# Reordering the first phase and the round boundaries of an eight-stage transformer kernel, joining two sets of experts, and 400 unread products in two waits of TensorE

## The chip, the cores and the metric

The kernel runs on one core of one Trainium2 chip. Its engines are TensorE (PE for products, PEld for loading weights), VectorE (DVE), ScalarE (ACT), GpSimd (POOL) and SyncE (SP, which issues DMAs). Each runs its own list of instructions in order; semaphores order the engines among themselves. The metric is the device time in microseconds (us), the median of several executions; before the change it was 2450.24 us (2449.69 to 2452.5 in 3 runs).

## The reference

The input is 32 sequences of 256 tokens with 128 features. Six sublayers follow each other, each with a layer norm ahead of it:

```python
x = x + 0.5 * quantised_product(ln(x), rhs)      # int8 rounding of rows, 128x128
x = x + graph_attention(ln(x))                   # Nystrom attention of sequence 0 (pseudo-inverse,
                                                 # 6 iterations), 16384 edges summed, a softmax
                                                 # over them scales every sequence's values
x = x + 0.5 * quantised_product(ln(x), rhs)
x = x + 0.5 * experts(ln(x))                     # top 2 of 8 experts per token, 128 -> 688 -> 128
x = x + attention(ln(x))                         # 16 heads of 8 over the batch
x = x + 0.5 * experts(ln(x))
```

## The kernel before

The 8192 tokens are eight groups of 1024 (`NG` = 8), and all activations stay on chip in `X`. The order of every engine is written out by hand.

**First phase** (`first_dve`, `first_act`, `first_pe`, once per group). It does the first quantised product of the group. DVE finds the scale and rounds (`q_dve`: quant, turned, scaled 0, scaled 1), POOL makes the integers (L446), PE turns them (L455) and multiplies in two halves (L465), DVE scales the halves (L431) and adds them to `X` (L438). The second half shares a PSUM bank with the first, so PE waits until DVE has read the first half (`q_half`). Then come the statistics of the next norm (L332 to L347 on DVE, a root on ACT at L356, the rows on ACT at L362) and the segment means (L489). In between lie 16 edge steps: DVE and ACT build one-hot tiles `EV` and `ER` (L1719, L1717 on DVE; for ten of sixteen steps ACT makes `ER` by a square L1730 and a relu L1734), PE multiplies them (L1446, four records per step). `LULL` puts 14 products of zeros per group (L1441) ahead of steps 1, 2, 8 and 10. `early_pe` and `early_act` do a piece of the later graph attention in groups 1 to 5 (for example L1393 and the copy L1406), `bands_pe` another in group 7 (L1357, L1359).

**Pseudo-inverse** (`b_pe`, `b_act`, `b_dve`), ends with the softmax weights `alpha`.

**Rounds** (`Round`, i = -2 to 10). A round pipelines different sublayers of different groups: attention of one group in 64 slots (`attend_*`), then up to two sets of experts (`experts_*`), each 8 experts of 3 slots. Light work is put at slots "beside" these (`Beside.put`). Rounds -2 and -1 have no attention, round -1 has the first experts of group 0, round 0 those of group 1, round 1 the attention of group 0 and the experts of group 2. Each engine walks the rounds in turn. A call of `experts_*` keeps two experts in flight and empties at its end: the results of the last two experts are turned back (L886), copied (L819) and stored (L821). The rows of a group are scattered to the experts by 16 indirect DMAs of POOL (L726) and gathered from them by 16 more (L743), which wait until all eight stores have landed. In round 0 the norm that follows the gather is placed at slots 8 to 10, on ACT (root L356) and DVE.

`ones_pool` sets the padding of the attention operands: 16 memsets (`operands`, L2342 and L2343) and 8 small ones (`rest`). POOL does them after `alpha`, ahead of the first scatter; SP waits for them (`a_ones`) before it loads keys in round 0.

Of the kernel before, what the change touches and what calls it, by code (L numbers as in the profile page):

```python
# [91 lines left out]
def build(nc, ins, out):  # L92
    ctx = ExitStack()
    with ctx:
# [157 lines left out]
        apart = [ar.take((SEQ,)) for _ in range(2)]  # L252
# [153 lines left out]

        def q_dve(dve, n, g, l, rows, where):
            tmp, side, qT, qI = where
            ch = Chain(dve, S["q_ch"], n * Q_CH)

            def quant():
                dve.wait_ge(S["ln_xn"], TG * (l + 1))
                ch.link(dve.tensor_reduce(amax, rows[:, :, :], AX.X, ALU.max, apply_absolute_value=True))
                ch.link(dve.tensor_scalar(qscale, amax, 1e-12, 1.0 / QMAX, ALU.max, ALU.mult))
                ch.link(dve.reciprocal(qinv, qscale))
                for t in range(TG):
                    dve.tensor_scalar(tmp[:, t, :], rows[:, t, :], qinv[:, t:t + 1], MAGIC, ALU.mult,
                                      ALU.add).then_inc(S["q_t"], 1)
                if where is ROUND_Q:
                    dve.wait_ge(S["q_t"], TG * (n + 1))  # L420
                    dve.tensor_scalar(qI, tmp, MAGIC, QMAX, ALU.subtract, ALU.min).then_inc(S["q_int"], 1)

            def turned():
                dve.wait_ge(S["q_tr"], n + 1)
                dve.tensor_scalar(qT, side.bitcast(BF16), -QMAX, None, ALU.max).then_inc(S["q_qT"], 1)

            def scaled(h):
                dve.wait_ge(S["q_mm"], 2 * n + h + 1)
                for t in range(HT):
                    u = h * HT + t  # L430
                    ch.step(dve.scalar_tensor_tensor(tmp[:, u, :], side_tiles(side)[:, t, :], qscale[:, u:u + 1],  # L431
                                                     RS[:, :], ALU.mult, ALU.mult))
                ch.wait()
# [14 lines left out]
        def q_pe(pe, n, where):  # L448
            _, side, qT, qI = where

            def turn():
                pe.wait_ge(S["q_int"], n + 1)
                yb = side.bitcast(BF16)
                for t in range(TG):
                    mm = pe.transpose(yb[:, t * P:(t + 1) * P], qI[:, t, :], identb[:, :])  # L455
                mm.then_inc(S["q_tr"], 1)

            def product(h):
                if h == 0:
                    pe.wait_ge(S["q_qT"], n + 1)  # L460
                else:
                    pe.wait_ge(S["q_half"], n + 1)
                for t in range(HT):
                    u = h * HT + t
                    mm = pe.matmul(side[:, t * P:(t + 1) * P], qT[:, u * P:(u + 1) * P], qrhs[:, :],  # L465
                                   start=True, stop=True)
                mm.then_inc(S["q_mm"], 1)

            return turn, lambda: product(0), lambda: product(1)
# [646 lines left out]
        def attend_act(act, n, beside, stored=None):  # L1116
# [18 lines left out]
            for i in range(NS):  # L1135
# [290 lines left out]
        LULL = {1: 2, 2: 2, 8: 6, 10: 4}  # L1426
# [295 lines left out]
        def edges_act(act, g, lo, hi):  # L1722

            for j in range(lo, hi):
                if j not in TAKEN:
                    continue
                q, n = j % DEEP, ones_made(g, j)
                if n > 2:
                    act.wait_ge(S["ed_a"], n - 2)
                act.activation(apart[n % 2], iota, ACT.Square,  # L1730
                               bias=nerf[:, bass.ds(EG * g + j, 1)]).then_inc(S["ed_sq"], 1)
                act.wait_ge(S["ed_mm"], EG * g + j + 1)
                act.wait_ge(S["ed_sq"], n)
                act.activation(ER[:, q, :], apart[n % 2], ACT.Relu, bias=one_c[:, 0:1],  # L1734
                               scale=-1.0).then_inc(S["ed_a"], 1)
# [220 lines left out]

        def rounds(eng, one):
# [23 lines left out]
        def round_dve(dve):  # L1981
# [62 lines left out]
            def one(R):  # L2044
                n = R.g(-1) if R.has(-1) else None
# [6 lines left out]
                if R.i == -1:  # L2052
                    b.put(*zip((12, 13, 39, 46), started.pop()))
# [6 lines left out]
                if r1_beside(R) == "attention":  # L2060
                    b.put(*r1(R))
                attend_dve(dve, n, ch, b)

                if R.i in FILL:
                    experts_dve(dve, R.after().heavy("m0", 0), fill(R))
                    return
# [5 lines left out]
                if R.has(2):  # L2072
                    ge = R.g(2)
                    le = [lambda: None] * 3 if ge == 0 else ln_dve(dve, L_MAIN + R.norm("e", 2), ge)
# [3 lines left out]
                    b.put((0, le[0]), (1, le[1]), (2, le[2]), (9, ee[0]), (10, ee[1]), (12, ee[2]), (13, ee[3]),  # L2078
                          (13, lambda: hold(dve, S["x_done"], NG + R.update("e", 2) + 1)),
                          (13, lq_[0]), (14, lq_[1]), (15, lq_[2]), (18, qq[0]), (20, qq[1]), (21, qq[2]), (22, qq[3]))  # L2080
# [29 lines left out]
        def round_act(act):  # L2110
# [57 lines left out]
            def one(R):  # L2168
                b = Beside()
# [7 lines left out]
                n = R.g(-1) if R.has(-1) else None  # L2177
                if opening(R):
# [3 lines left out]
                if R.i in FILL:  # L2182
                    experts_act(act, [(0, R.after().heavy("m0", 0), fill(R))], R.g(1))
# [20 lines left out]
                if R.has(2):  # L2204
# [3 lines left out]
                    if ge > 0:  # L2208
                        le = ln_act(act, L_MAIN + R.norm("e", 2), ge, xn2)
                        te = e_turn_act(act, ge)  # L2210
                        b.put((1, le[0]), *zip((3, 3, 4, 4), le[1:]), (5, te[0]), (6, te[1]))
                    if R.has(0):
                        b.put((6, lambda: hold(act, S["m_cmb"], R.run(SUMS, "c0") + 1)))
                    b.put((10, ee[0]), (11, ee[1]), (11, ee[2]), (15, lq_[0]),
                          (16, lambda: act.wait_ge(S["e_fin"], ge + 1)), *zip((16, 16, 17, 17), lq_[1:]))
                    if R.i == FIRST:
                        b.put(*((20, part) for part in ln_act(act, L_MAIN + R.norm("e", 3), 1, xn2)))
                if R.i == 1:
                    experts_act(act, [(0, R.after().heavy("m0", 0), b)], R.g(1))
# [6 lines left out]
                experts_act(act, [(1, R.heavy("m1", -2), b), (0, N.heavy("m0", 0), heavy(N))], R.g(1))  # L2226

            rounds(act, one)

        def round_pe(pe):  # L2230
# [46 lines left out]
            def one(R):  # L2277
                n = R.g(-1) if R.has(-1) else None
# [16 lines left out]
                if R.i in FILL:  # L2295
                    experts_pe(pe, [(0, R.after().heavy("m0", 0), fill(R))], R.g(1))
# [24 lines left out]
                if R.i == 1:  # L2321
                    experts_pe(pe, [(0, R.after().heavy("m0", 0), b)], R.g(1))
# [4 lines left out]
                experts_pe(pe, [(1, R.heavy("m1", -2), b), (0, N.heavy("m0", 0), heavy(N))], R.g(1))  # L2327
# [3 lines left out]
        ONES = 4 * DEPTH + 2 * 4  # L2331

        def ones_pool(pool):

            ch = Chain(pool, S["a_ones"], 0)

            def operands():
                pool.wait_ge(S["alpha"], 1)
                for k in range(DEPTH):
                    for tile in (KA[k].rearrange("p g t -> p (g t)"), QA[k]):  # L2340
                        f = tile.bitcast(F32)
                        ch.link(pool.memset(f[32:64, :], 0.0))  # L2342
                        ch.link(pool.memset(f[64:P, :], 0.0))  # L2343

            def rest():
                for k in range(2):
# [8 lines left out]
        def round_pool(pool):  # L2355
            def one(R):
# [31 lines left out]
                if R.i == FIRST:  # L2388
                    operands, rest = ones_pool(pool)
                    operands()  # L2390
# [3 lines left out]
                if R.has(1):  # L2394
# [3 lines left out]
                    if n1 is None:  # L2398
                        s0[1]()
                if R.i == 0:  # L2400
# [11 lines left out]
        def round_sp(sp):  # L2412
            def one(R):
                w, n1 = R.g(1), R.heavy("m1", -2)
# [18 lines left out]
                if R.i in (-1, 0, 1):  # L2433
# [3 lines left out]
                    else:  # L2437
                        experts_open_sp(sp, 0, N.g(0), n0, 0, w)
                    experts_sp(sp, 0, n0, b, 0, w)
                    if R.i == 0:  # L2440
                        sp.wait_ge(S["a_ones"], ONES)
# [142 lines left out]
        def _(act):  # L2584
# [16 lines left out]
            def first_act(g):  # L2601
# [9 lines left out]
                ll = ln_act(act, ln2(g), g)  # L2611
                edges_act(act, g, 2, 8)
                early_act(act, g)
# [19 lines left out]
        def _(dve):  # L2633
# [26 lines left out]
            def first_dve(g):  # L2660
# [26 lines left out]
                edges_dve(dve, g, 8, 10)  # L2687
                l2[2]()
                edges_dve(dve, g, 10, 16)
# [10 lines left out]
        def _(pe):  # L2700
# [13 lines left out]
            def first_pe(g):  # L2714
                qq = q_pe(pe, g, FIRST_Q)
                edges_pe(pe, g, 0, 1)
# [4 lines left out]
                edges_pe(pe, g, 1, 3)  # L2721
# [4 lines left out]
                edges_pe(pe, g, 3, 5)  # L2726
                if isinstance(g, int) and g == NG - 1:
                    bands_pe(pe)
                qq[2]()
# [30 lines left out]
```

## Time and profile before

| | |
|---|---|
| median of 3 runs | 2450.24 us |
| the profiled execution | 2459.05 us |
| its span, first to last instruction | 2457.2 us |
| PE, DVE, ACT, POOL busy | 82%, 57%, 49%, 26% of the span |
| mean granted clock of TensorE | 0.932 of full speed |

A record has a start and a duration in us. In brackets stands how long the engine had been idle before it and whose work it was then waiting for. The granted clock is 1.00 at 2.4 GHz and 0.50 at 1.2 GHz. Matmul records overlap, so a run of them is shorter than the sum of its records.

### The profile page before, as it was taken

The page shows a single profiled execution, that of the slowest core. Times are in us where ns is not written, and L with a number is a line of the kernel's source. Part 1 is how long each engine was busy: PE and PEld are TensorE (multiplying, and loading weights), DVE is VectorE, ACT ScalarE, POOL GpSimd, SP SyncE. Part 2 cuts the span into 40 slices and gives each one's busy share as a digit, 9 for nine tenths or more (in the row PEclk, how much of TensorE's full clock was granted, in tenths as well). Part 3 has the DMA queues.
Part 4 walks back from the last instruction along what each step waited for, and adds up shares of the span by engine and source line. Part 5 has one row for each costly group of instructions (what it writes and reads, how often), then busy time and mean ns, then how long its engine had stood idle before and what let it go on. Part 6 is the DMA issues. An engine that isn't in the chain of part 4 may idle for free.

```text
span 2457.2 us, 38274 instructions
## 1 busy us (share of the span) xinstructions
PE 2027.2 (82%) x13466; PEld 1601.4 (65%) x13466; DVE 1398.3 (57%) x3917; ACT 1204.0 (49%) x2574; POOL 647.6 (26%) x664
## 2 busy tenths in 40 slices
PE   3877872588788788998899899989998999789884
PEld 2666552476557556876787678667866876666763
DVE  4776626453556675566656665756584365355522
ACT  3665313444446456555645654665464546245421
POOL 3111003323130133234223332332243133022052
PEclk9899875799899999999999999999999999899987
DMA  7100000112211322322132213223222312312121
GB/s 237 50 1 1 2 0 0 32 43 63 59 46 43 74 53 62 86 56 57 57 92 63 67 50 80 70 57 72 65 63 65 90 52 65 84 41 56 37 64 47
DMA packets 228943, 141.24 MB, mean 57 GB/s; under 512 B 116489, under 2 KB 206732, under 8 KB 228754
## 3 DMA queue, kind: packets, MB, share of 16 engines
q1 hardware_dynamic: 174320, 85.60, 14.3%
q0 software_dynamic: 16960, 34.74, 4.9%
q10 hardware_dynamic: 37474, 18.46, 2.7%
q8 instruction: 109, 1.79, 0.3%
q14 instruction: 80, 0.66, 0.1%
HBM read 82.48 MB, written 57.16 MB: 57 GB/s over the span
## 4 chain that ended last, share of the span: by engine, by line
PE 53%; DVE 21%; ACT 13%; issue 6%; DMA 4%; POOL 2%; SPq 2%; ACTq 0%; POOLq 0%; DVEq 0%
PE PS L908 15%; PE PS L876 9%; PE PS L1207 4%; PE PS L1170 3%; PE PS L1188 3%; PE PS L1193 3%; DVE AR L1085 2%; ACT AR L362 2%; PE PS L1446 2%; ACT AR L1141 2%; DVE xnT L1269 2%; DVE small L332 2%; DVE AR L795 2%; PE PS L911 2%; ACT xn L362 1%
## 5 line engine op out<-in xcount | busy, mean ns | idle before, releaser
L908 PE MATMUL PS<-AR,W 128*128 128x256 f32 x2560 | 637.6, 396 | 31.4 <-DVE AR L795 16.2
L795 DVE TENSOR_TENSOR AR<-AR,PS 128x512 f32<-128x512 f32 (+1 forms) x384 | 228.6, 597 | 616.4 <-ACT AR L837 496.2
L908 PEld LDWEIGHTS PS<-AR,W 128*128 128x128 f32 x2560 | 486.5, 199 | 99.7 <-DVE AR L797 18.5
L837 ACT ACTIVATE AR<-PS 128x512 f32<-128x512 f32 (+1 forms) x384 | 200.9, 525 | 540.4 <-PE PS L908 415.2
L1141 ACT ACTIVATE AR<-PS 128x512 f32<-128x512 f32 x512 | 303.6, 600 | 227.8 <-PE PS L1193 222.4
L1085 DVE TENSOR_REDUCE AR<-PS 128x2 f32<-128x512 f32 x512 | 335.1, 688 | 134.1 <-PE PS L1170 130.1
L876 PE MATMUL PS<-AR,WO 128*128 128x256 f32 (+1 forms) x1536 | 356.9, 382 | 0.0
L876 PEld LDWEIGHTS PS<-AR,WO 128*128 128x128 f32 (+1 forms) x1536 | 295.0, 193 | 42.5
L1170 PE MATMUL PS<-AR 128*128 128x256 bf16 x1024 | 202.4, 284 | 42.1 <-DVE AR L1085 26.0
L743 POOL DMA_INDIRECT AR<-YE,gidx1c x128 | 129.0, 1008 | 381.8 <-issue 278.8
L743 POOL DMA_INDIRECT AR<-YE,gidx x128 | 128.6, 1005 | 346.8 <-ACT AR L1141 303.3
L1188 PE MATMUL PS<-AR 128*128 128x256 bf16 x1024 | 202.5, 280 | 13.6 <-ACT AR L1141 11.4
L1193 PE MATMUL PS<-AR,pick 128*128 128x256 bf16 x1024 | 198.6, 276 | 0.0
L726 POOL DMA_INDIRECT XE<-AR,sidx x128 | 130.8, 1022 | 256.3 <-DVE AR L795 128.3
L726 POOL DMA_INDIRECT XE<-xn,sidx x128 | 125.5, 981 | 211.5 <-ACT AR L1141 119.7
L1446 PE MATMUL PS<-AR 128*128 128x256 f32 x512 | 135.8, 416 | 52.1 <-ACT AR L1734 51.9
L1170 PEld LDWEIGHTS PS<-AR 128*128 128x128 bf16 x1024 | 99.2, 118 | 102.0 <-DVE AR L1085 51.8
L1446 PEld LDWEIGHTS PS<-AR 128*128 128x128 f32 x512 | 102.2, 208 | 74.6 <-DVE AR L1719 27.1
L1207 PE MATMUL PS<-AR 128*32 128x256 f32 x2048 | 140.0, 392 | 8.1 <-ACT AR L1141 8.1
L1188 PEld LDWEIGHTS PS<-AR 128*128 128x128 bf16 x1024 | 102.6, 117 | 49.8 <-ACT AR L1141 43.0
L362 ACT ACTIVATE AR<-X,small 128x128 f32<-128x128 f32 x248 | 102.4, 489 | 18.3 <-DVE small L347 17.5
L1193 PEld LDWEIGHTS PS<-AR,pick 128*128 128x128 bf16 x1024 | 101.7, 99 | 7.4
(357 smaller groups left out, 2717.7 us busy)
## 6 DMA issues: line engine op xcount, KB each, us to landing
AR<-XE SPq DMA_DIRECT2D x128, 128.0 KB, 2.2
YE<-AR ACTq DMA_DIRECT2D x128, 128.0 KB
AR<-QD SPq DMA_DIRECT2D x384, 32.0 KB
QD<-AR SPq DMA_DIRECT2D x8, 768.0 KB, 5.2
AR<-KD SPq DMA_DIRECT2D x64, 96.0 KB
W<-in_L_ffn_w_kernel_dram SPq DMA_DIRECT2D x2, 2560.0 KB, 13.4
OD<-AR SPq DMA_DIRECT2D x128, 36.0 KB
X<-in_L_attn_dense_dram SPq DMA_DIRECT2D x8, 512.0 KB, 4.2
```

The source lines that it names most:

```text
L726: pool.indirect_dma_start(rows_of(p, g), bass.IndirectOffsetOnAxis(ap=sidx[tab][:, k, t:t + 1], axis=0), rows[:, t, :], None, bounds_check ...
L743: pool.indirect_dma_start(yg[:, k, t, :], None, results_of(p, g), bass.IndirectOffsetOnAxis(ap=at[:, k, t:t + 1], axis=0), bounds_check=E ...
L795: ins = dve.tensor_tensor(hf[:, cols], gl[i % 2][:, cols], H[:, 2 * (i % 2) + 1, cols], ALU.mult)
L876: mm = pe.matmul(Y[:, 0, 0:CAP], WO[rows, e, b, :], hid[e % 2][rows, b, :], start=(b == 0), stop=(b == HBLK - 1))
L908: mm = pe.matmul(H[:, b0, b * CAP:(b + 1) * CAP], w0[:, e, hb * P:(hb + 1) * P], xeT[e % 2], start=True, stop=True)
L1085: dve.tensor_reduce(mx[c % 2][:, :, b], score_bank(c, b).rearrange("p (h q) -> p h q", h=2), AX.X, ALU.max).then_inc(S["a_mx"], 1)
L1141: act.activation(EX[:, li, :], H[:, 2 + i % 2, :], ACT.Exp, scale=A_SCALE).then_inc(S["a_ex"], 1)
L1170: mm = pe.matmul(score_bank(c, b)[:, h * 256:(h + 1) * 256], keys(c, P, h, b), queries(c, b), start=True, stop=True)
L1188: pe.matmul(o[:, h * 256:(h + 1) * 256], keys(c, P, h, b), queries(c, b), start=(h == 0), stop=False, skip_group_check=True)
L1193: mm = pe.matmul(o.rearrange("p (h q t) -> p q h t", h=2, q=2)[:, q], pick[:, q * PB + b:q * PB + b + 1].broadcast_to([P, P]), MP[c % 2].r ...
L1207: mm = pe.matmul(Y[32 * j:32 * j + 32, 0, r * 256:(r + 1) * 256], VA[c % 2][:, 4 * r + j, h, :], EX[:, 4 * r + j, h * 256:(h + 1) * 256], ...
L1446: mm = pe.matmul(H[:, u, 0:SEQ], ER[:, q, u * P:(u + 1) * P], EV[:, q, :], start=False, stop=False)
```

## The change

1. **First phase.** PE does the means first, then edge step 0, the turn, step 1, both half products, the early piece, and steps 2 to 15; the second half product of this phase goes to another bank (`product_bank`) and waits for nothing on DVE. DVE takes "turned" before edge steps 2 to 4, then both scalings and the update of `X`, and does steps 5 to 15 after it. ACT makes the early copy before steps 2 to 7 and issues each square one step ahead, with three buffers. `LULL` shrinks from 14 to 8 products per group.
2. **Padding.** `operands` (16 memsets) moves on POOL behind the scatter of group 0 in round -1, with a semaphore of its own (`a_zero`) for SP; `rest` stays.
3. **Rounds -2 and -1.** The quantisation moves from slot 18 to 19, behind the statistics of the next norm, and the steps after it one slot later; the update of `X` with the encoded rows of group 1 moves from slot 39 to 46, behind the routing of group 0.
4. **Rounds -1 and 0** are one call of `experts_*` on PE, ACT and DVE, so the pipeline does not empty between the two sets; SP's loads count on from 8. POOL and SP keep round 0. The slots beside round 0's experts are as they were.
5. **Rounds 1 to 5.** The statistics of the edge norm move from experts' slots 0 and 1 to attention slots 58 and 61, its root on ACT from slot 1 to the end of the attention, just ahead of the last copy of sums; the scale moves from slot 2 to 1.
6. **Products.** `keep_busy` issues 200 products of `identb` with `onesb`, 128x128 in bf16, into a bank that nobody reads, in round -2 ahead of the turn of group 0, and 200 in round -1 ahead of the turn of group 1.

```diff
-        apart = [ar.take((SEQ,)) for _ in range(2)]
+        apart = [ar.take((SEQ,)) for _ in range(3)]
+        def product_bank(where, h):
+            return PS[:, 0, :] if where is FIRST_Q and h == 1 else where[1]
...
-                else:
+                elif where is ROUND_Q:
                     pe.wait_ge(S["q_half"], n + 1)
...
+            beside(NS)
             if n is not None:
                 out(NC - 1, 3)
...
-        LULL = {1: 2, 2: 2, 8: 6, 10: 4}
+        LULL = {2: 2, 8: 4, 10: 2}
...
+            for j in mine[:1]:
+                square(j)
+            for j, follows in zip(mine, mine[1:] + [None]):
+                n = ones_made(g, j)
+                if follows is not None:
+                    square(follows)
                 act.wait_ge(S["ed_mm"], EG * g + j + 1)
                 act.wait_ge(S["ed_sq"], n)
...
-                    b.put(*zip((12, 13, 39, 46), started.pop()))
+                    b.put(*zip((12, 13, 46, 46), started.pop()))
+                if R.i > 0 and R.has(2):
+                    le = ln_dve(dve, L_MAIN + R.norm("e", 2), R.g(2))
+                    b.put((58, le[0]), (61, le[1]))
...
-                          (13, lq_[0]), (14, lq_[1]), (15, lq_[2]), (18, qq[0]), (20, qq[1]), (21, qq[2]), (22, qq[3]))
+                          (13, lq_[0]), (14, lq_[1]), (17, lq_[2]), (19, qq[0]), (21, qq[1]), (22, qq[2]), (23, qq[3]))
...
+                if R.i > 0 and R.has(2):
+                    le = ln_act(act, L_MAIN + R.norm("e", 2), R.g(2), xn2)
+                    b.put((NS, le[0]))
...
-                if R.i in FILL:
-                    experts_act(act, [(0, R.after().heavy("m0", 0), fill(R))], R.g(1))
+                if R.i == -1:
+                    experts_act(act, [(0, N.after().heavy("m0", 0), fill(N)) for N in (R, R.after())], run_of(R))
...
+        def keep_busy(pe, k):
+            for _ in range(k):
+                pe.matmul(H[:, 3, 0:P], identb[:, :], onesb[:, :], start=True, stop=True)
...
-                    b.put(*((0, part) for part in q_pe(pe, NG + 1, ROUND_Q)))
+                    b.put((0, lambda: keep_busy(pe, 200)), *((0, part) for part in q_pe(pe, NG + 1, ROUND_Q)))
...
+                    if R.i == FIRST:
+                        b.put((20, lambda: keep_busy(pe, 200)))
...
+                    if R.i == -1:
+                        operands()
...
-                        sp.wait_ge(S["a_ones"], ONES)
+                        sp.wait_ge(S["a_zero"], ZEROS)
...
-                edges_dve(dve, g, 2, 6)
                 qq[1]()
-                edges_dve(dve, g, 6, 7)
+                edges_dve(dve, g, 2, 5)
                 qq[2]()
-                edges_dve(dve, g, 7, 8)
                 qq[3]()
...
-                edges_dve(dve, g, 8, 10)
+                edges_dve(dve, g, 5, 7)
                 l2[2]()
-                edges_dve(dve, g, 10, 16)
+                edges_dve(dve, g, 7, 16)
...
+                edges_pe(pe, g, 0, 1)
                 qq[0]()
+                edges_pe(pe, g, 1, 2)
                 qq[1]()
+                qq[2]()
```

## Rows read from the trace of the kernel before

**Rows 1.** Windows: stretch, length, busy us (records) per engine, granted clock, DMA share, GB/s.

```profile
51.67:249.91 198.24, 157.99 (x841) 128.41 (x840) 140.52 (x503) 113.76 (x262) 29.02 (x9) 0.93 0.11 31
240.06:246.86 6.80, 6.80 (x33) 5.42 (x33) 0.01 (x1) 0.00 (x0) 0.00 (x0) 0.84 0.00 0
372.60:396.60 24.00, 0.02 (x1) 0.00 (x0) 16.96 (x44) 8.01 (x17) 13.93 (x17) 0.50 0.00 0
396.60:425.20 28.60, 14.54 (x66) 11.54 (x66) 16.92 (x65) 13.50 (x29) 7.51 (x13) 0.50 0.00 1
425.20:444.80 19.60, 0.01 (x1) 0.00 (x0) 13.26 (x52) 4.77 (x10) 10.77 (x11) 0.50 0.11 34
```

**Rows 2.** Timeline, DVE, first phase: start, duration, engine, line, what, [idle before <-releaser].

```profile
162.21 1.22 DVE L438 TENSOR_TENSOR X<-X,tmp 128x1024 f32<-128x1024 f32 x1
```

**Rows 3.** Timeline, POOL, the same group of the first phase.

```profile
174.11 3.62 POOL L446 TENSOR_SCALAR xnT<-tmp 128x1024 bf16<-128x1024 f32 x1 [24.46 <-DVE tmp L417]
```

**Rows 4.** Timeline, ACT, the same group of the first phase.

```profile
178.31 3.18 ACT L362 ACTIVATE AR<-X,small 128x128 f32<-128x128 f32 x8 [0.73 <-DVE small L347]
...
181.40 0.49 ACT L1730 ACTIVATE AR<-AR 128x256 f32<-128x256 f32 x1
...
181.99 0.51 ACT L1734 ACTIVATE AR<-AR,one_c 128x256 f32<-128x256 f32 x1
...
187.33 1.01 ACT L1406 COPY AR<-PS 128x1024 f32<-128x1024 f32 x1 [1.83 <-PE PS L1393]
```

**Rows 5.** Timeline, PE, the same group of the first phase.

```profile
171.67 5.42 PE L1446 MATMUL PS<-AR 128*128 128x256 f32 x24 [1.80 <-ACT AR L1734]
...
178.66 1.85 PE L489 MATMUL PS<-AR,xn 128*128 128x16 f32 x16
...
183.58 0.61 PE L455 MATMUL PS<-identb,xnT 128*128 128x128 bf16 x8
...
185.21 2.00 PE L1393 MATMUL PS<-wv,AR 128*128 128x128 f32 x16
```

**Rows 6.** Timeline, DVE, second quantised product of groups 0 and 1.

```profile
391.12 3.96 DVE L417 TENSOR_SCALAR AR<-AR,small 128x128 f32<-128x128 f32 x8
...
403.19 1.22 DVE L438 TENSOR_TENSOR X<-X,AR 128x1024 f32<-128x1024 f32 x1
...
442.38 1.66 DVE L417 TENSOR_SCALAR AR<-AR,small 128x128 f32<-128x128 f32 x8
...
450.33 1.23 DVE L438 TENSOR_TENSOR X<-X,AR 128x1024 f32<-128x1024 f32 x1
```

**Rows 7.** Timeline, PE, the same stretch, to the first expert.

```profile
396.67 1.01 PE L455 MATMUL PS<-identb,AR 128*128 128x128 bf16 x8 [24.05 <-DVE AR L421]
...
444.82 1.03 PE L455 MATMUL PS<-identb,AR 128*128 128x128 bf16 x8 [19.61 <-DVE AR L421]
...
455.78 0.69 PE L867 MATMUL PS<-ident,AR 128*128 128x128 f32 x2 [6.65 <-DMA AR<-XE]
```

**Rows 8.** Timeline, PE, from the first set of experts into the second.

```profile
541.36 2.75 PE L876 MATMUL PS<-AR,WO 128*128 128x256 f32 x12
...
562.69 0.38 PE L867 MATMUL PS<-ident,AR 128*128 128x128 f32 x2
...
570.48 0.38 PE L867 MATMUL PS<-ident,AR 128*128 128x128 f32 x2
...
580.77 0.66 PE L886 MATMUL PS<-ident,AR 128*128 128x128 f32 x2 [6.45 <-ACT AR L815]
```

**Rows 9.** Timeline, ACT, the same stretch.

```profile
548.94 0.36 ACTq L821 DMA_DIRECT2D YE<-AR  x1
...
577.92 0.30 ACT L356 ACTIVATE small<-small,epsc 128x8 f32<-128x8 f32 x1 [6.96 <-DVE small L342]
```

**Rows 10.** Timeline, POOL, the same stretch.

```profile
551.70 1.05 POOL L743 DMA_INDIRECT AR<-YE,gidx  x1 [25.79 <-DMA YE<-AR]
```

**Rows 11.** Timeline, PE, where the attention of group 2 gives way to experts.

```profile
1172.05 5.38 PE L908 MATMUL PS<-AR,W 128*128 128x256 f32 x16 [2.85 <-DVE AR L795]
```

More of the change, by code:

```diff
@@ L430, in scaled @@
                     u = h * HT + t
-                    ch.step(dve.scalar_tensor_tensor(tmp[:, u, :], side_tiles(side)[:, t, :], qscale[:, u:u + 1],
-                                                     RS[:, :], ALU.mult, ALU.mult))
-                ch.wait()
+                    ch.step(dve.scalar_tensor_tensor(tmp[:, u, :], side_tiles(product_bank(where, h))[:, t, :],
+                                                     qscale[:, u:u + 1], RS[:, :], ALU.mult, ALU.mult))
+                if h == 1 or where is ROUND_Q:
+                    ch.wait()
                 if h == 0:
@@ L1722, in edges_act, with square @@
         def edges_act(act, g, lo, hi):
[L1724 to L1730, printed above, removed]
-                               bias=nerf[:, bass.ds(EG * g + j, 1)]).then_inc(S["ed_sq"], 1)
+            mine = [j for j in range(lo, hi) if j in TAKEN]
+            def square(j):
+                n = ones_made(g, j)
+                if n > 3:
+                    act.wait_ge(S["ed_a"], n - 3)
+                act.activation(apart[n % 3], iota, ACT.Square,
+                               bias=nerf[:, bass.ds(EG * g + j, 1)]).then_inc(S["ed_sq"], 1)
+            for j in mine[:1]:
+                square(j)
+            for j, follows in zip(mine, mine[1:] + [None]):
+                n = ones_made(g, j)
+                if follows is not None:
+                    square(follows)
                 act.wait_ge(S["ed_mm"], EG * g + j + 1)
                 act.wait_ge(S["ed_sq"], n)
-                act.activation(ER[:, q, :], apart[n % 2], ACT.Relu, bias=one_c[:, 0:1],
+                act.activation(ER[:, j % DEEP, :], apart[n % 3], ACT.Relu, bias=one_c[:, 0:1],
                                scale=-1.0).then_inc(S["ed_a"], 1)
@@ L2061, in one @@
                     b.put(*r1(R))
+                if R.i > 0 and R.has(2):
+                    le = ln_dve(dve, L_MAIN + R.norm("e", 2), R.g(2))
+                    b.put((58, le[0]), (61, le[1]))
                 attend_dve(dve, n, ch, b)
-                if R.i in FILL:
-                    experts_dve(dve, R.after().heavy("m0", 0), fill(R))
+                if R.i == -1:
+                    for N in (R, R.after()):
+                        experts_dve(dve, N.after().heavy("m0", 0), fill(N))
                     return
@@ L2168, in one @@
             def one(R):
+                if R.i == 0:
+                    return
                 b = Beside()
@@ L2208, in one @@
                     if ge > 0:
[L2209 removed]
                         te = e_turn_act(act, ge)
[L2211 removed]
+                        b.put(*zip((3, 3, 4, 4), le[1:]), (5, te[0]), (6, te[1]))
                     if R.has(0):
                         b.put((6, lambda: hold(act, S["m_cmb"], R.run(SUMS, "c0") + 1)))
[L2214 to L2215 removed]
+                    b.put((10, ee[0]), (11, ee[1]), (11, ee[2]), (16, lq_[0]),
+                          (17, lambda: act.wait_ge(S["e_fin"], ge + 1)), *zip((17, 17, 18, 18), lq_[1:]))
                     if R.i == FIRST:
@@ L2218, in one @@
                 if R.i == 1:
-                    experts_act(act, [(0, R.after().heavy("m0", 0), b)], R.g(1))
+                    experts_act(act, [(0, R.after().heavy("m0", 0), b)], run_of(R))
                     return
@@ L2294, in one @@
                     pe.wait_ge(S["a_osb"], 4 * NC * (n + 1))
-                if R.i in FILL:
-                    experts_pe(pe, [(0, R.after().heavy("m0", 0), fill(R))], R.g(1))
+                if R.i == -1:
+                    experts_pe(pe, [(0, N.after().heavy("m0", 0), fill(N)) for N in (R, R.after())], run_of(R))
                     return
@@ L2321, in one @@
                 if R.i == 1:
-                    experts_pe(pe, [(0, R.after().heavy("m0", 0), b)], R.g(1))
+                    experts_pe(pe, [(0, R.after().heavy("m0", 0), b)], run_of(R))
                     return
@@ L2355, in round_pool @@
         def round_pool(pool):
+            operands, rest = ones_pool(pool)
             def one(R):
```

45 lines of the change are left out of this document (25 added, 20 removed).

## The prediction

> **What bounds the kernel now.** I read the windows first, then the timelines of single engines in the stretches that the change touches. No engine is full for long; each stretch has its own chain, so each edit is priced in its stretch and the results are added.
>
> In the first phase the window from the end of group 0's update of X to that of group 7's lasts 198.24 us, 28.3 per group, while DVE is busy 140.52 / 7 = 20.1 us per group and PE 157.99 / 7 = 22.6 [rows 1]. So neither engine sets the 28.3: waits between them do. In group 4 the update that precedes it ends at 163.43 [rows 2], POOL takes the rounded rows at 174.11 and is done at 177.73 [rows 3], yet PE turns them only at 183.58 [rows 5]. In between PE stands in its own list behind edge step 2, whose relu ACT issues at 181.99 behind eight rows of a norm [rows 4]. That is 5.8 us of waiting per group for an order, not for data.
>
> Between the pseudo-inverse and the first expert PE has two long waits, 24.0 us and 19.6 us, with the clock at 1.2 GHz, and the work between them, 14.54 us busy, runs at 1.2 GHz too [rows 1]. The reader is to see that these waits end with DVE (rounding) and with the scatter's DMA [rows 7], not with PE.
>
> **The change part by part.** All differences are made in the profiled execution, whose own time is 2459.05 us (span 2457.2); the median is 8.81 lower, so the difference is then taken from the median, 2450.24.
>
> *First phase.* In the new order PE turns the rows right after step 0. The loop that then closes on PE, from step 2 of one group to step 2 of the next, is: 14 edge steps at 5.42 / 6 = 0.90, 12.6; the means, 1.85; steps 0 and 1, 1.8; the turn, 0.61, and as much for the eight half products; the early piece, 2.0 [rows 5]; then ACT's copy, 1.01, a square and a relu, 0.49 and 0.51 [rows 4], with 0.3 of semaphore delay, 2.3. The six zero products that remain in the loop (eight per group, two of them ahead of step 2) are at most 0.22 each, the price of one of a step's four passes; I take 0.9 for all. Sum 22.7 us. The second loop goes through rounding: from the update's end to POOL's end 177.73 - 163.43 = 14.3 [rows 2, 3], 0.4 more because four more DVE steps now lie ahead of the rounding, then from the turn to the end of the update, for which the round version of group 1 gives 444.82 to 451.56, 6.7, at the lower clock and with the wait between the halves [rows 6, 7]. Sum 21.4. The two are so close that the larger holds, and DVE's 20.1 lies below both. PE's 22.6 busy at a mean clock of 0.93, less six zero products and with the 2.3 of waiting for ACT, gives 24.3 as the upper end. I take 23.3 for groups 1 to 5 and 22.2 for 6 and 7, which have no early piece: 5 x 23.3 + 2 x 22.2 = 161, against 198.24, a gain of 37. Ends: 157 (all loops at full clock) and 175 (25 per group, if the edge rings of eight tiles add a wait per group).
>
> Group 0 gains about 3, an estimate of half of one later group. The bands of group 7 hold PE 6.8 us [rows 1] ahead of the second half product now; in the new order they come after it, so they leave the 198.24 and lengthen the tail behind the last update; DVE and ACT work beside them there, so I put 3 on the tail, between 0 and 6.8. First phase together: -37, between -25 and -43.
>
> *Padding, quantisation.* In group 0 the rounding and the making of integers take 396.67 - 391.12 = 5.55 us, in group 1 444.82 - 442.38 = 2.44; the eight roundings alone take 3.96 against 1.66 [rows 6, 7]. Only group 0 has POOL's memsets beside it. With those moved behind the scatter, 3.1 us go, and 0.4 more from a short scale ahead of it. The statistics that DVE does between turn and half product go into DVE's wait for ACT's rows: from the turn to the end of the update it is 7.74 us in group 0, 6.74 in group 1 [rows 6, 7], so 1.0 goes. The update of group 1 leaves the routing of group 0 (as long as the update of X in [rows 6], 1.2 us; I put half of it beside PE's counts): 0.5. POOL's scatter, and with it the first expert at 455.78 [rows 7], comes 5 us earlier. Between 3.5 and 7. The 16 memsets then stand behind the scatter; POOL's next work there is 30 us away and SP's wait for them comes a whole set of experts later, so they cost nothing. If POOL were late there, the second scatter would be late by as much.
>
> *Rounds -1 and 0 joined.* Here the trace speaks against the change. The second layer of expert 6 begins at 541.36 [rows 8]; then the pipeline empties, the last store is issued at 548.94 [rows 9], the gather starts at 551.70 [rows 10], and ACT's root behind it, at slot 9 of the next set, ends its wait at 577.92 [rows 9]. ACT and DVE wait there in order, the gelu of slot 9 stands behind, and PE idles 6.45 us until 580.77 [rows 8]. When the sets are joined, a store follows two experts later, each 570.48 - 562.69 = 7.79 us [rows 8]: 541.36 + 15.6 + 1.4 (from that point to the store of an expert) = 558.4. The gather starts 9.5 us later, and the root too, as its slot is unchanged. What is saved by not emptying, about 3 us of PE, only lets PE arrive earlier at the same wait. All that follows in round 0 hangs on that root. Cost +9.5, between +6 and +12; nothing below zero, since the eighth store can't come sooner in the longer pipeline.
>
> *Rounds 1 to 5.* At each start of experts ACT loads a table for the root between the first two gelus and PE stands 2.85 us at slot 1 [rows 11]; five rounds show it, 2.65 to 2.85 us each, the one of rows 11 the typical one. With root and statistics in the attention, whose last slots leave DVE free, the wait goes; ACT's last copy of sums now stands behind the root, whose 0.30 [rows 9] is the cost. I take -2.6 per round, -13 in all, between -8 and -18. The scale at slot 1 and the later rounding add no wait that I find: what they are ahead of is due a set of experts later.
>
> *Products.* Eight 128x128 products take 0.61 us at 2.4 GHz and 1.01 at 1.2 [rows 5, 7], so 200 take between 10 and 25 us, depending on how soon the clock rises; I take 14, nearest to the faster row. The first 200 then end about 6 us ahead of the turn, which itself comes 4.5 earlier than 396.67; the second 200 end as long ahead of theirs. What does PE do after such a gap? After 6.45 us of idleness two transposes take 0.66 instead of 0.38 [rows 8]: the clock has fallen. So the chain behind the products meets the low clock again, and I price them at 0, between -6 (the 14.54 us of [rows 1] at 0.61 / 1.01 of their time) and +5.7 (the first 200 at 1.2 GHz throughout, 25 us, ending after the turn could start).
>
> A rule speaks against this part. The Trainium skill, "TensorE: Matmul & The Clock Gate", section "HAM oscillation - how this bites in real kernels", describes bursts of products separated by waits, of which every burst starts cold again. By it the 400 products buy nothing unless they last up to the work that they are to speed; the row of 0.66 us agrees.
>
> **Sum:** -37 - 5 + 9.5 - 13 + 0 = -45.5; 2450.24 - 45.5 = 2405 us.
>
> **The rivals.** (a) *The products carry the clock* through to the first experts: -6 more, 2399. For it: they fill most of both waits. Against it: the transposes after 6.45 us. Chance 0.08.
> (b) *The joined experts cost nothing*, because ACT reaches slot 9 late anyway: 9.5 less, 2395. Against it: ACT stood there 6.96 us [rows 9]. Chance 0.12.
> (c) *The first phase gains half*, because ACT's relu of step 2, behind the early copy, or the ring of eight tiles adds 2.5 us per group: 18 more, 2423. For it: every loop above is tight. Chance 0.16.
> (d) *The clock falls in the first phase* with the fewer zero products, and the kernel ends slower. PE's part of the loop, 20.4, costs 1.01 / 0.61 = 1.66 times as much at 1.2 GHz, so a group takes 22.7 + 13.5 f for a share f at the lower clock. The rest of the change is worth -8.5; it ends slower from 29.5 us per group, f = 0.5. At f = 0.75 it is 32.8, 7 x 4.5 = 31 more than now, about 2473. Against it: f is about 0.14 now [rows 1], and the longest waits of PE become shorter. Chance 0.04.
>
> **How the numbers follow.** Forecast as summed, 0.60. The range 2386 to 2428 takes in (a), (b), (c) and most of the bounds: the ends of the first phase alone reach 2399 to 2417, those of the joined experts and of rounds 1 to 5 add about 5 each way, and the pseudo-inverse, which has its own clock history, 3. Left out is (d) and the case that two terms fail together. Within 0.2% (5 us, about what a measurement of this kernel can tell from no change) lies next to nothing, 0.02; slower 0.04; faster 0.94.
>
> **What would show it.** Right: updates of X 22 to 24.5 us apart in groups 1 to 7, the turn following POOL at once; eight roundings of group 0 near 1.7 us; the first gather starting some 20 us after the second layer of expert 6 begins (10.3 now, [rows 8, 10]), and PE idle for over 14 us at slot 9 of round 0; no wait of 2.85 us at the starts of rounds 1 to 5; a clock back at 1.2 GHz when group 0 is turned. Wrong: updates still 26 us or more apart; no longer wait at that slot; transposes between the two waits at half their time.

## The result, and the profile after

The changed kernel takes 2452.39 us (median), the kernel before 2447.86; the ratio is 1.0023 (95% interval 1.0012 to 1.0033). It is slower by 0.2%, where 2405 us was forecast, with 0.94 on faster. The profiled execution of the changed kernel took 2448.46 us (span 2446.7), that of before 2459.05, so the two traces lie 10.6 us apart in the other direction; what follows goes by stretches of the traces, and the totals by medians.

Up to round 0 the forecast holds, but for the pseudo-inverse, which it put at no change. The timeline of DVE after, the updates of `X` in the first phase (groups 0, 3, 4, 7), answers to [rows 2]:

```profile
45.48 1.23 DVE L442 TENSOR_TENSOR X<-X,tmp 128x1024 f32<-128x1024 f32 x1
...
117.00 1.22 DVE L442 TENSOR_TENSOR X<-X,tmp 128x1024 f32<-128x1024 f32 x1
140.44 1.23 DVE L442 TENSOR_TENSOR X<-X,tmp 128x1024 f32<-128x1024 f32 x1
...
209.86 1.22 DVE L442 TENSOR_TENSOR X<-X,tmp 128x1024 f32<-128x1024 f32 x1
```

The windows of after (columns as in [rows 1]): from the end of group 0's update to that of group 7's, then the pseudo-inverse, then from its last product to the first expert:

```profile
46.71:211.08 164.37, 144.05 (x779) 120.29 (x779) 138.49 (x503) 107.88 (x262) 29.71 (x9) 0.94 0.17 49
256.97:328.34 71.37, 54.21 (x329) 39.56 (x329) 28.28 (x65) 12.15 (x30) 0.35 (x1) 0.86 0.00 1
328.34:408.56 80.22, 45.70 (x487) 40.95 (x487) 51.60 (x184) 26.46 (x57) 25.88 (x33) 0.67 0.05 17
```

The last two of these stretches in the windows of before:

```profile
293.83:370.58 76.75, 59.59 (x329) 42.35 (x329) 28.28 (x65) 12.17 (x30) 0.35 (x1) 0.78 0.00 1
370.58:455.78 85.20, 18.84 (x86) 14.12 (x86) 54.67 (x184) 26.57 (x57) 38.28 (x45) 0.50 0.05 15
```

The first phase shrinks from 198.24 us [rows 1] to 164.37, the pseudo-inverse from 76.75 to 71.37 with the same 329 products at a higher mean clock (0.86 against 0.78), the rest from 85.20 to 80.22. The timeline of PE after shows the two sets of products, the turns of groups 0 and 1 and the first expert, as in [rows 7]:

```profile
330.31 13.59 PE L2259 MATMUL PS<-onesb,identb 128*128 128x128 bf16 x200
350.92 1.03 PE L459 MATMUL PS<-identb,AR 128*128 128x128 bf16 x8 [7.03 <-DVE AR L424]
...
378.25 13.53 PE L2259 MATMUL PS<-onesb,identb 128*128 128x128 bf16 x200
398.83 1.03 PE L459 MATMUL PS<-identb,AR 128*128 128x128 bf16 x8 [7.05 <-DVE AR L424]
...
408.56 0.69 PE L871 MATMUL PS<-ident,AR 128*128 128x128 f32 x2 [5.41 <-DMA AR<-XE]
```

The first expert starts at 408.56 and not at 455.78 [rows 7]: 47.2 us are won. The products end 7 us ahead of each turn, and the turn again takes 1.03 us, at 1.2 GHz. Then the lead shrinks. PE after, at the seam of the joined experts, as in [rows 8]; then POOL and ACT, as in [rows 9, 10]:

```profile
492.42 2.76 PE L880 MATMUL PS<-AR,WO 128*128 128x256 f32 x12
...
527.72 3.78 PE L912 MATMUL PS<-AR,W 128*128 128x256 f32 x8 [7.24 <-DVE AR L801]
542.93 0.66 PE L890 MATMUL PS<-ident,AR 128*128 128x128 f32 x2 [11.44 <-ACT AR L819]
...
513.97 1.05 POOL L747 DMA_INDIRECT AR<-YE,gidx  x1 [36.14 <-DMA YE<-AR]
...
540.09 0.30 ACT L356 ACTIVATE small<-small,epsc 128x8 f32<-128x8 f32 x1 [21.24 <-DVE small L342]
```

The gather starts 21.6 us behind the second layer of expert 6 (10.3 before), ACT's root waits 21.24 us in place of 6.96, PE stands 7.24 and 11.44 us. Where PE resumes, 542.93 stands against 580.77: 37.8 us are left of the lead. From there it shrinks in rounds 1 to 5, where nothing was expected to be lost: at the turns of these rounds it is 38.8, 30.3, 21.3, 13.0 and 4.4 us. The view of waits gives what PE waited for, the total in us, the number of waits and the longest. After, for DVE's rounding and for its scaled half product:

```profile
PE PS L459 <- DVE AR L424: 31.7, 8, 7.1
...
PE PS L469 <- DVEq L439: 15.1, 7, 2.5
```

The same wait in the view of before stands at four turns, two of them those of [rows 7]:

```profile
PE PS L455 <- DVE AR L421: 44.4, 4, 24.1
```

The turns of rounds 1 to 5 after wait 3.46, 2.58, 3.73, 3.73 and 3.73 us. In round 3, PE and then DVE after:

```profile
1207.69 1.03 PE L459 MATMUL PS<-identb,AR 128*128 128x128 bf16 x8 [3.73 <-DVE AR L424]
1208.52 2.02 PE L912 MATMUL PS<-AR,W 128*128 128x256 f32 x4
...
1219.17 0.61 PE L469 MATMUL PS<-qrhs,AR 128*128 128x128 bf16 x4 [2.50 <-DVEq L439]
1219.57 3.41 PE L912 MATMUL PS<-AR,W 128*128 128x256 f32 x8
...
1202.95 0.69 DVE L799 TENSOR_TENSOR AR<-AR,PS 128x512 f32<-128x512 f32 x1 [3.25 <-ACT AR L841]
1203.56 1.21 DVE L416 TENSOR_REDUCE small<-AR 128x8 f32<-128x1024 f32 x1
...
1206.94 0.69 DVE L424 TENSOR_SCALAR AR<-AR 128x1024 bf16<-128x1024 f32 x1
1207.55 1.22 DVE L985 TENSOR_TENSOR xn<-tmp,AR 128x1024 f32<-128x1024 f32 x1
...
1210.67 0.68 DVE L799 TENSOR_TENSOR AR<-AR,PS 128x512 f32<-128x512 f32 x1
```

And before, the same round, PE and then DVE:

```profile
1228.52 0.38 PE L886 MATMUL PS<-ident,AR 128*128 128x128 f32 x2
1229.02 0.62 PE L455 MATMUL PS<-identb,AR 128*128 128x128 bf16 x8
1229.73 1.13 PE L908 MATMUL PS<-AR,W 128*128 128x256 f32 x4
...
1228.27 0.69 DVE L421 TENSOR_SCALAR AR<-AR 128x1024 bf16<-128x1024 f32 x1
1228.99 0.69 DVE L795 TENSOR_TENSOR AR<-AR,PS 128x512 f32<-128x512 f32 x1
1229.59 1.22 DVE L981 TENSOR_TENSOR xn<-tmp,AR 128x1024 f32<-128x1024 f32 x1
```

Before, the rounding ended at 1228.96 and the turn began 0.06 us later, at 1229.02. The view shows no wait there, but there was nothing to spare: PE was done with its previous products at 1228.90, just ahead of the rounding. The change moves DVE's scale and rounding to the next slot (18 to 19) in round -2 and in rounds 1 to 5 alike, as they share these lines, and leaves PE's turn at slot 20. The work that followed behind the wait ran at 1.2 GHz (four products in 2.02 us, not 1.13). From turn to turn the round takes 1447.85 - 1207.69 = 240.2 us, 231.9 before (1460.89 - 1229.02).

### The profile page after: what moved, and what is told of

It reads as the page before. It is cut to its first block and busy times, and to the rows that moved or that the text cites. A ratio compares the mean times of both kernels' runs of the same rounds, so it can differ in the third digit from the quotient of the medians.

```text
span 2446.7 us, 38969 instructions
## 1 busy us (share of the span) xinstructions
PE 2040.2 (83%) x13818; PEld 1620.9 (66%) x13818; DVE 1391.7 (57%) x3917; ACT 1190.1 (49%) x2569; POOL 647.1 (26%) x664
```

## The experiments

**The slots put back.** The changed kernel with DVE's and ACT's slots of the quantised product as before the change, in round -2 too; all else as changed.

```diff
-  (13, lq_[0]), (14, lq_[1]), (17, lq_[2]), (19, qq[0]), (21, qq[1]), (22, qq[2]), (23, qq[3]))
+  (13, lq_[0]), (14, lq_[1]), (15, lq_[2]), (18, qq[0]), (20, qq[1]), (21, qq[2]), (22, qq[3]))
-  (16, lq_[0]), (17, lambda: act.wait_ge(S["e_fin"], ge + 1)), *zip((17, 17, 18, 18), lq_[1:])
+  (15, lq_[0]), (16, lambda: act.wait_ge(S["e_fin"], ge + 1)), *zip((16, 16, 17, 17), lq_[1:])
```

> The changed kernel with one thing undone: in rounds 1 to 5 the norm ahead of the quantised product, and the scaling, rounding and update behind it, go back to the slots that DVE and ACT had for them before, while PE's slots, the norm in the attention, the joined experts, the 400 products and the first phase stay as changed. Theory (late rounding): PE's slots for the turn and the two half products were never moved, so with the rounding one slot later PE stands at them. In the changed kernel the turns of rounds 1 to 5 wait 3.46, 2.58, 3.73, 3.73 and 3.73 us, the second half products 2.50 more, and the round from turn to turn is 8.6 us longer than before. With the slots back these waits go, and the 2.85 us that the norm's move takes away at the start of the experts stays gone: 5 x (8.6 + 2.6) = 56 less than the changed kernel's 2452, about 2396 (2388 to 2406). Rival (the norm in the attention, or the clock after it, costs the rounds their time): the waits at the turns go but others take their place, 2440 to 2455.

2410.25 us, ratio to before 0.9858 (0.9831 to 0.9884): 42 us less than the changed kernel, so the cause is found, but not the 56 expected. (In round -2 the slots put back cost about 1 us: group 0 takes 7.85 us from its turn to the end of its update, and 6.74 in the changed kernel.) The timeline of PE in round 3 of this kernel: the turn, and the work behind it, without a wait and at 2.4 GHz:

```profile
1187.47 0.62 PE L459 MATMUL PS<-identb,AR 128*128 128x128 bf16 x8
1188.18 1.13 PE L912 MATMUL PS<-AR,W 128*128 128x256 f32 x4
```

The missing 14 us are those of the norm's move: the round is 232.0 us long, as before. A later run prices that move alone.

**The late slots alone.** The kernel before with only the edit above, reversed.

> The kernel before with one part of the change alone: DVE's and ACT's slots for the norm, scaling, rounding and update of the quantised product in rounds 1 to 5 one slot later, PE's as they were. Late rounding: five turns of PE wait about 3.5 us each, the clock falls behind the waits, 8 us per round, 40 in all: 2448 + 40 = 2488 (2478 to 2496). Rival (it is the move of the other norm): within 5 us of 2448.

2498.89 us, ratio 1.021 (1.0174 to 1.0246), 49 us slower, where about 40 was expected. Its timeline of PE in round 3:

```profile
1250.34 1.04 PE L455 MATMUL PS<-identb,AR 128*128 128x128 bf16 x8 [3.73 <-DVE AR L421]
```

The same 3.73 us stand at four of its five turns (3.18 at the other). One slot on two engines costs the kernel before about as much as it costs the changed one. DVE's slot and ACT's were not moved one without the other.

**Without the products**, and **the sets apart again**, each alone (the first diff shows round -1, round -2 loses its set likewise; the second shows DVE, and ACT, PE and SP follow it):

```diff
-  b.put((0, lambda: keep_busy(pe, 200)), *((0, part) for part in q_pe(pe, NG + 1, ROUND_Q)))
+  b.put(*((0, part) for part in q_pe(pe, NG + 1, ROUND_Q)))
```

```diff
-  if R.i == -1:
-      for N in (R, R.after()):
-          experts_dve(dve, N.after().heavy("m0", 0), fill(N))
+  if R.i in FILL:
+      experts_dve(dve, R.after().heavy("m0", 0), fill(R))
```

> The changed kernel without the 400 unread products. Priced at nothing: they last 13.59 and 13.53 us, then PE waits 7.03 and 7.05 us more and the turn behind takes 1.03 us, as slow as before. So 2452, plus or minus 3. Rival (they carry the clock into the transposes, the router and the first experts): 4 to 8 us slower than the changed kernel, 2456 to 2460. Other rival (the power they draw or their place in the queue costs): 2 to 5 us faster.

> The changed kernel with the experts of rounds -1 and 0 apart again, as before the change. Theory (joining delays the first gather): from the quantised turn of round 0 to the point where PE resumes at slot 9 it took 49.65 us before (531.12 to 580.77) and 60.92 after (482.01 to 542.93), so apart it is 9 to 11 us faster: 2452 - 10 = 2442 (2439 to 2445), and the gather starts some 10 us after the second layer of expert 6 begins. Rival (ACT and DVE are late at slot 9 anyway, or later waits take the gain up): within 3 us of 2452.

Without the products 2456.65 us, ratio 1.0035 (1.0016 to 1.0054), which overlaps the changed kernel's interval; the median lies in the rival's range (2456 to 2460), and not within 3 us of 2452, so a gain of a few us by the products stays possible. With the sets apart 2443.25 us, ratio 0.9978 (0.9958 to 0.9998): 9 us less, as expected; the two intervals don't overlap. The timelines of POOL and PE with the sets apart: the gather starts 10.7 us earlier than in the changed kernel, PE waits 6.50 us and resumes 10.5 us earlier.

```profile
503.28 1.05 POOL L747 DMA_INDIRECT AR<-YE,gidx  x1 [24.42 <-DMA YE<-AR]
...
532.41 0.66 PE L890 MATMUL PS<-ident,AR 128*128 128x128 f32 x2 [6.50 <-ACT AR L819]
```

**The norm back too.** The slots back, and the edge norm of rounds 1 to 5 back from the attention; the diff shows DVE, and ACT's root goes from the end of the attention to slot 1.

```diff
-  b.put((58, le[0]), (61, le[1]))
-  b.put((1, le[2]))
+  b.put((0, le[0]), (1, le[1]), (2, le[2]))
```

> As the run with the rounding back in its old slots (2410 us, 42 less than the changed kernel), and the other norm too goes back from the attention to the first slots of the experts, so that rounds 1 to 5 are as they were before the change. It prices the norm's move alone. Theory (no gain): with the rounding back the rounds were 232.0 us from turn to turn, against 231.9 before, although the wait of 2.85 us at the start of the experts had gone; the shorter start (65.5 us from the last output of the attention to the turn, 67.8 before) was given back where the attention met 1.5 us of lower clock that it had not met before. So 2410, within 4. Rival (the prediction's term): the norm's move is worth 13 us and its undoing gives 2423.

2411.74 us, ratio 0.986 (0.9829 to 0.989), against 2410.25, ratio 0.9858: the move is worth nothing that can be seen, and not 13 us. With the move the stretch from the last output of the attention to the turn is 65.5 us (1121.99 to 1187.47) and was 67.8 before (1161.26 to 1229.02), so the wait of [rows 11] is gone and 2.3 us are gained there. Part of that comes back in the attention. The windows over the same work, from a router's products (16 of 128x8) to PE's next wait, before and then with the slots back:

```profile
1346.30:1364.90 18.60, 18.20 (x204) 13.52 (x204) 14.97 (x44) 10.28 (x22) 9.44 (x10) 1.00 0.30 78
```

```profile
1304.80:1324.90 20.10, 19.75 (x204) 13.85 (x204) 15.06 (x44) 10.23 (x22) 9.28 (x10) 0.92 0.28 73
```

The same 204 products take 1.5 us more, at a clock of 0.92, with PE hardly idle; the low stretch that followed the wait at the start of the experts now lies elsewhere in the round. In round 4 it lies at the start of the experts (a clock of 0.72 from 1354 to 1360), in round 5 behind a wait of 2.07 us (0.57 from 1608 to 1612). That the gain is given back is measured; that the clock takes it is read from these rows and was not tried by itself.

**PE's slots moved along** instead of DVE's moved back, and then with the attention's split of the queries (`afront_dve`) out of DVE's slot 19 as well (the second diff):

```diff
-  b.put((20, qq[0]), (21, qq[1]), (22, qq[2]))
+  b.put((21, qq[0]), (22, qq[1]), (23, qq[2]))
```

```diff
-  at = (0, 0, 0, 1, 7) if turned_last(R) else (3, 3, 3, 6, 15 if R.r is None and R.i == 1 else 19)
+  at = (0, 0, 0, 1, 7) if turned_last(R) else (3, 3, 3, 6, 15 if R.r is None and R.i == 1 else 21)
```

> The changed kernel, with PE's turn and two half products of rounds 1 to 5 one slot later (21, 22, 23 in place of 20, 21, 22), and DVE and ACT left at their later slots. Theory (it is the order between the engines, not the later slot itself): as good as the rounding in its old slots, 2410 within 5. Rival (what follows the update one slot later is late as well, or the last slots are too full): half of the 42 us stays, 2425 to 2440.

> As the run with PE's turn one slot later (2430 us), and DVE's three steps that split the attention's queries in two parts at slot 21 and no longer at slot 19. In that run the turn no longer waits, but behind it PE waits 2.96 us for DVE's gating multiply of the next layer: DVE has the scaling and rounding (4 us) and the split (3 us) both at slot 19, where before the change they stood at 18 and 19 with a multiply in between. Theory (one slot too full): the 2.96 us and the clock behind them go, 2410 to 2415. Rival (the later update itself is late for something): stays at 2425 to 2432.

2429.97 us, ratio 0.9934 (0.9916 to 0.9952), and 2434.17, ratio 0.9946 (0.9928 to 0.9965): each wins back only about half of the 42 us, so neither the order between the engines alone nor one full slot explains them. PE and DVE of the first, where the wait is now one for the multiply that the next layer needs, behind rounding and split in one slot:

```profile
1201.48 3.15 PE L912 MATMUL PS<-AR,W 128*128 128x256 f32 x8 [2.96 <-DVE AR L799]
...
1196.92 0.69 DVE L424 TENSOR_SCALAR AR<-AR 128x1024 bf16<-128x1024 f32 x1
1197.53 1.22 DVE L985 TENSOR_TENSOR xn<-tmp,AR 128x1024 f32<-128x1024 f32 x1
...
1200.66 1.01 DVE L799 TENSOR_TENSOR AR<-AR,PS 128x512 f32<-128x512 f32 x2
```

PE of the second: that wait has gone, and the second half product waits instead.

```profile
1203.79 0.40 PE L469 MATMUL PS<-qrhs,AR 128*128 128x128 bf16 x4 [2.15 <-DVEq L439]
```

In both places tried, this work one slot later on DVE makes PE wait, for the one product or for the other.

**More products**: the slots back, and 310 in place of each 200.

> The rounding back in its old slots (2410), and 310 products in place of each 200. The second 110 take 0.055 us each in the faster rows, 6.1 us in all, so the products then end about 1 us ahead of the turn and not 7. If the higher clock holds over that gap, the turn takes 0.61 and not 1.03 us, and the work up to the second set of products and the first experts runs faster: 4 to 8 us less, 2402 to 2406. If the clock there is no matter, or what waits is DVE and ACT anyway: within 2 us of 2410. If the products overrun the rounding: 0 to 3 us more.

2410.82 us, ratio 0.9846 (0.9815 to 0.9878), the same as with 200. Its timeline of PE around group 0's turn:

```profile
333.05 19.95 PE L2259 MATMUL PS<-onesb,identb 128*128 128x128 bf16 x310
353.66 0.62 PE L459 MATMUL PS<-identb,AR 128*128 128x128 bf16 x8 [0.66 <-DVE AR L424]
356.58 0.40 PE L469 MATMUL PS<-qrhs,AR 128*128 128x128 bf16 x4 [2.30 <-DVE AR L428]
358.26 0.40 PE L469 MATMUL PS<-qrhs,AR 128*128 128x128 bf16 x4 [1.28 <-DVEq L439]
361.14 1.12 PE L561 MATMUL PS<-ident,AR 128*128 128x128 f32 x4 [2.48 <-DVE X L442]
...
364.72 2.07 PE L581 MATMUL PS<-wv,AR 128*128 128x128 f32 x8 [0.68 <-ACT AR L569]
```

Now the turn runs at 2.4 GHz (0.62 us), but three waits of 2.30, 1.28 and 2.48 us follow it, and eight products of the values then take 2.07 us, as slow as with 200 (2.07). What is saved on the turn, 0.41 us, comes back as a longer wait for DVE: 2.30 us, and 1.89 with 200. The Trainium skill, "TensorE: Matmul & The Clock Gate", section "HAM oscillation - how this bites in real kernels", describes bursts of products between waits, each of which starts cold again. These rows agree with it in part: behind the first two waits the half products still have the higher clock (0.40 us, and 0.61 with 200), and behind the third the clock is 0.50.

**Both repairs together**: the slots back and the sets apart; then without products; then with the norm back as well, which leaves of the change its first phase, the memsets and the later update of group 1 in round -1.

> The rounding back in its old slots (2410) and the experts of rounds -1 and 0 apart (2443 against 2452 when done alone). The two stand in different stretches, so both gains should add: 2410 - 9 = 2401 (2397 to 2405). Rival (a later wait takes up what round 0 gives): 2406 to 2411.

> The fastest so far (rounding back in its slots, experts of rounds -1 and 0 apart: 2397 us) without the 400 products. By the run with 310 products, which carried the clock to the turn and gained nothing, they are worth nothing: 2397 within 3. Rival (taking them out of the changed kernel gave 2457 against 2452; if that was no accident): 2400 to 2403.

> As the run before it (no products, rounding back, experts apart), with the norm of rounds 1 to 5 back in the experts as well. What is then left of the change is its first phase, the moved memsets and the shorter second product. By the traces that part gains 455.78 - 408.56 = 47 us up to the first expert: 2447 - 47 = 2400 (2394 to 2405). Rival (the rounds wait for something else, so that not all of an earlier start arrives at the end): 2405 to 2420.

2397.42 us, ratio 0.9798 (0.9768 to 0.9827): the two gains add, and this version beats both kernels by about 2%. Without the products 2408.79, ratio 0.985 (0.9822 to 0.9878), more than even the rival's 2400 to 2403; with the norm back too 2409.59, ratio 0.9851 (0.9822 to 0.9881), on the same chip, which again prices the norm's move at nothing and the first phase with what belongs to it at 37 us by the ratio (29 to 44). In the trace of this last kernel the first expert starts at 417.93, 38 us earlier than before and not 47, as its pseudo-inverse takes 75.6 us and not 71.4. Since the first two ran on different chips, they were set side by side, with 40 products as a third:

> The fastest version again (rounding back, experts of rounds -1 and 0 apart, 400 products), to stand beside the next two on one chip: 2399 within 4, that is 0.980 of the kernel before.

> The same without the products. Priced at nothing: within 2 us of the run with 400. If the earlier pairs were no accident: 5 to 10 us slower, with groups of 23.4 us in the first phase throughout.

> The same with 20 products in each of the two waits. They last some 3 us of the 20 and leave the clock as low as with none. No price: as the other two. Clock: as the run with none. Presence in the program alone: as the run with 400.

With 400: 2397.57 us, ratio 0.9791 (0.9773 to 0.981). With none: 2404.10, ratio 0.9816 (0.979 to 0.9841). With 40: 2401.88, ratio 0.9811 (0.9792 to 0.983). The intervals overlap. In the traces of the three, the end of the pseudo-inverse and the turn of group 1, between which both sets stand, are 71.6, 71.5 and 71.6 us apart, so the products gain nothing in the stretch that they were put into. Yet all pairs lean the same way, by 4 to 7 us on one chip. In the traces of all three pairs of 400 and none, part of the lead is there before the first product: 3.5, 2.9 and 2.3 us at the end of the pseudo-inverse. What that is stays open, and so does a gain of a few us in the total.

## Why the prediction was wrong

| term | forecast | shown |
|---|---|---|
| first phase, up to the pseudo-inverse | -37 | -36.9 (293.83 to 256.97 at its start) |
| pseudo-inverse | 0, within 3 | -5.4 |
| padding, quantisation, products | -5 and 0 | -5.0 |
| rounds -1 and 0 joined | +9.5 (6 to 12) | +11.3 in the traces from round 0's turn (49.65 to 60.92), 1.9 less from the first expert on, +9 undone alone |
| rounds 1 to 5, the norm | -13 (-8 to -18) | 0 |
| rounds 1 to 5, the later rounding | 0 | +42 |

The step that failed is the last sentence on rounds 1 to 5: "The scale at slot 1 and the later rounding add no wait that I find: what they are ahead of is due a set of experts later." That may hold for the update of `X`, which no run moved by itself. It is false of PE's turn, two slots behind the rounding in the same set, whose slot the diff leaves alone. The list of the change names the move under rounds -2 and -1 only, although the lines that it changes are those of round -2 and of rounds 1 to 5. The prediction did name it for rounds 1 to 5, but put it at nothing by the update's due time, and did not look up a turn such as round 3's, where the trace of before had nothing to spare. No rival named it, so the range missed too. Put into the sum, -45.5 becomes about -45.5 + 42 + 13 - 5.4 = +4, near the +4.5 of the medians. That it comes so near is partly luck: the -5.4 and other terms are differences of one trace each, and the executions of the kernel before lie between 2437.64 and 2452.5 us.

The second miss is the norm's move, whose -2.6 per round was taken from the wait alone: the wait went, and the round stayed as long. The third is the pseudo-inverse, put at nothing within 3 us: it took 5.4 us less.

Most of the signs that the prediction named for itself came true, and none of those against it; no sign asked how long a round from turn to turn is, where the loss was.

Point by point for the rest: groups 1 to 5 took 23.4 us on average (22.2 to 25.0), with 23.3 forecast, but groups 6 and 7 took 23.5 and 23.7 and not 22.2, so groups 1 to 7 gave 33.9 us, with 37 forecast, while group 0 gave 5.0 and not 3 and the tail grew by 2 and not 3. That the total of the first phase is met to 0.1 us is thus a sum of misses that cancel. The turn does not follow POOL at once: 1.8 to 2.7 us lie between in groups 1 to 7, where it was 5.85 in group 4 before.

The eight roundings of group 0 take 1.66 us. The gather of the joined experts came 21.6 us behind, with about 20 forecast, and PE stood 18.7 us in two waits where more than 14 was forecast.

Two workings of the prediction do not come out of their rows: the upper end of 24.3 us per group (22.6 - 0.9 + 2.3 is 24.0), which nothing hangs on, and the 10 to 25 us for 200 products (0.61 and 1.01 us for eight make 15 to 25); they took 13.59 and 13.53, with 14 forecast.

The products ended 7 us ahead of the turn, with 6 forecast, and the clock was at 1.2 GHz there; that they carry the clock to the experts (rival a) is refuted by the row of 1.03 us, that the joined experts cost nothing (rival b) by 9 us, that the first phase gains half (rival c) by its 164.37 us. Of (d) nothing was seen: the clock of that stretch was 0.94, and 0.93 before. The pseudo-inverse was granted 0.86, 0.78 before. Its shorter time goes with the new first phase in most traces: of 14 kernels with it, 13 show 71.2 to 71.6 us and one 75.6, while the two traces with the old one show 76.8 and 75.6. Why one differs stays open.

## What to carry to other kernels

In a hand-written order, a producer that is moved by a slot must be held against every consumer on every other engine, in every round that shares the code. The trace gives what there is to spare even where it shows no wait: from the end of the producer to the point where the consumer's engine is free, here nothing (1228.96 against 1228.90). A wait that is taken away need not be worth its length: here 2.3 us were gained at the start of the experts, and the round stayed as long. Unread products gained nothing in the stretch that they led up to, as its work was cut up by waits of its own: even when they carried the clock to the turn, the waits behind it took the gain.

## What was not expected of the hardware

The granted clock fell where PE was not waiting: in the attention of the kernel with the slots back, 0.92 with 19.75 of 20.10 us busy, while before the same products had 1.00. Waits of 0.96 and 0.78 us stand just ahead in both kernels, so they alone don't tell the two apart. And groups 3 to 5 of the first phase take either about 22.2 or about 23.4 us, in different patterns from kernel to kernel with the same code there.
